# The layer weight of the heads: multiplied on VectorE ahead of the residual, instead of on GpSimd

**Profiler page.** The page is one execution under the profiler, slowest core; times in us unless marked ns, Lnnn a source line. Parts: engine busy times, 40 slices in busy tenths (PEclk is TensorE's granted clock), DMA queues, the critical chain, the costliest instruction groups (busy, mean ns, idle before and its releaser), DMA issues.

```text
span 515.7 us, 7880 instructions
## 1 busy us (share of the span) xinstructions
PE 385.0 (75%) x2512; PEld 280.2 (54%) x2512; DVE 428.3 (83%) x738; ACT 319.5 (62%) x529; POOL 90.3 (18%) x109
## 2 busy tenths in 40 slices
PE   1689788794989999752799998798985000499997
PEld 0468677684978888642444443343432000388886
DVE  4384959899798889896699999799999999968783
ACT  0224338682678579555733334499999699876840
POOL 2211320644063352644000000000000100000000
PEclk9999959597799799695799999999999555599999
DMA  7950302021222243302000000000000200004435
GB/s 207 351 167 2 111 13 97 28 83 43 82 83 84 83 125 86 121 1 81 0 2 0 0 0 0 1 0 0 0 0 1 81 0 1 0 15 150 137 108 163
DMA packets 29086, 32.31 MB, mean 63 GB/s; under 512 B 1496, under 2 KB 27736, under 8 KB 28032
## 3 DMA queue, kind: packets, MB, share of 16 engines
q1 hardware_dynamic: 28528, 31.43, 19.1%
q10 hardware_dynamic: 528, 0.52, 0.3%
HBM read 23.49 MB, written 8.45 MB: 62 GB/s over the span
## 4 chain that ended last, share of the span: by engine, by line
DVE 30%; PE 29%; issue 22%; ACT 12%; DMA 2%; POOL 2%; DVEq 1%; ACTq 1%; SPq 0%; POOLq 0%
PE psum L1012 11%; DVE arena L1422 5%; PE psum L902 4%; PE psum L915 4%; PE psum L892 3%; ACT arena L687 3%; ACT arena L659 3%; ACT arena L697 2%; DVE arena L1138 2%; ACT arena L611 2%; DVE arena L1252 2%; DVE arena L1206 2%; PE psum L858 2%; PE psum L869 1%; DVE arena L1318 1%
## 5 line engine op out<-in xcount | busy, mean ns | idle before, releaser
L987 PE MATMUL psum<-arena 128*128 x576 | 127.4, 382 | 12.5 <-ACT arena L659 8.9
L1012 PE MATMUL psum<-arena 128*128 128x256 f16 x576 | 65.7, 277 | 53.0 <-ACT arena L758 52.3
L987 PEld LDWEIGHTS psum<-arena 128*128 128x128 f16 x576 | 56.7, 98 | 82.9 <-issue 18.6
L1012 PEld LDWEIGHTS psum<-arena 128*128 128x128 f16 x576 | 56.6, 100 | 62.3 <-issue 52.7
L659 ACT ACTIVATE arena<-psum 128x1024 f32 (+1 forms) x48 | 48.8, 1017 | 41.3 <-PE psum L987 41.3
L611 ACT ACTIVATE arena<-arena 128x64 f32<-128x64 f32 x128 | 44.1, 427 | 4.4 <-DVE arena L1285 4.0
L902 PE MATMUL psum<-arena 128*128 128x65 f32 x256 | 37.4, 295 | 8.6 <-DVE arena L1206 8.6
L588 ACT ACTIVATE arena<-arena 128x128 f32<-128x128 f32 x128 | 39.9, 388 | 5.2 <-POOL arena L442 5.1
L902 PEld LDWEIGHTS psum<-arena 128*128 128x128 f32 x256 | 35.2, 213 | 9.9 <-DVE arena L1206 9.9
L496 POOL PARTITION_ALL_REDUCE arena<-arena x4 | 2.7, 680 | 198.4 <-DVE arena L1516 76.8
L915 PE MATMUL psum<-arena 128*128 128x130 f32 x192 | 33.2, 326 | 0.6 <-DVE arena L1219 0.5
(11 more groups left out here) (164 smaller groups left out, 741.6 us busy)
## 6 DMA issues: line engine op xcount, KB each, us to landing
arena<-m_rows SPq DMA_DIRECT2D x8, 1024.0 KB, 4.8
arena<-in_ctx SPq DMA_DIRECT2D x32, 128.0 KB, 2.9
h_rows<-arena SPq DMA_DIRECT2D x8, 512.0 KB, 3.5
arena<-h_rows SPq DMA_DIRECT2D x8, 512.0 KB, 4.7
out_y<-arena SPq DMA_DIRECT2D x7, 512.0 KB, 3.2
arena<-in_x SPq DMA_DIRECT2D x1, 2048.0 KB, 13.9
arena<-in_x SPq DMA_DIRECT2D x1, 1024.0 KB, 6.0
arena<-in_L_ffn_w_gate SPq DMA_DIRECT2D x1, 768.0 KB, 7.8
```

Of the source, the lines that this page charges most:

```text
L987: last = nc.tensor.matmul(psum[:, m, :], wT[:, wp, k, m * P:(m + 1) * P], xs[:, xp, k, ds(tb * S, S)], start=n == 0, stop=n == 3 * KH - 1)
L1012: last = nc.tensor.matmul(psum[:, 2 * p + c // 2, (c % 2) * H:(c % 2 + 1) * H], os_[:, 2 * p + op, t * S + c * P:t * S + (c + 1) * P], wdT ...
```

**Old kernel.**

| what | value |
|---|---|
| median of 3 runs | 519.0 us (518.77 to 519.95) |
| the profiled execution: its own time | 517.57 us |
| its span in the trace | 515.7 us |
| PE busy | 385.0 us (75%) |
| VectorE (DVE) busy | 428.3 us (83%), 738 instructions |
| ScalarE (ACT) busy | 319.5 us (62%) |
| GpSimd (POOL) busy | 90.3 us (18%), 109 instructions |
| mean granted TensorE clock | 0.87 |

**Computes.**

```
x = x + xattn(layernorm(x), ctx, ctx, gates, ln_weight)
    # hst = (qk * D / normalizer) @ v, per head
    # hn  = (hst - mean) / sqrt(var + 1e-5)
    # hn  = hn * (1 + ln_weight)            <- the layer weight of the heads
x = x + ffn(layernorm(x), w_gate, w_up, w_down)
```

**Patch.** GpSimd's four multiplications of a row (128x256 each) are taken out. VectorE multiplies two chunks at a time (128x512) by the layer weight, read by a broadcast access, directly ahead of the residual add of the same two chunks, which waits for it. The residual now waits for ScalarE's heads instead of for GpSimd.

```diff
-            def scale_heads(r, c):
-                if r is None:
-                    return
-                need(pool, f"heads_out{c}", r.b + 1)
-                v = cen[r.par][:, c, :]
-                pool.tensor_tensor(out=v, in0=v, in1=lnw, op=ALU.mult).then_inc(s[f"scaled{c}"], 1)
...
                 mask(at(3), 1)
-                scale_heads(at(5), 1)
-                scale_heads(at(5), 0)
                 mask(at(3), 2)
                 mask(at(3), 3)
-                scale_heads(at(5), 3)
-                scale_heads(at(5), 2)
                 norm_rstd(at(4))
...
             def residual(r, i):
                 if r is None:
                     return
-                need(dve, f"scaled{2 * i}", r.b + 1)
-                need(dve, f"scaled{2 * i + 1}", r.b + 1)
+                need(dve, f"heads_out{2 * i}", r.b + 1)
+                need(dve, f"heads_out{2 * i + 1}", r.b + 1)
+                if r.b == 0 and i == 0:
+                    dve.wait_ge(s["lnw_ready"], 1)
+                pair = cen[r.par][:, 2 * i:2 * i + 2, :]
+                V.tensor_tensor(pair, pair, lnw.unsqueeze(1).to_broadcast([P, 2, H]), ALU.mult)\
+                    .then_inc(s[f"scaled{i}"], 1)
+                need(dve, f"scaled{i}", r.b + 1)
                 row = xh[:, r.b, 2 * i:2 * i + 2, :]
                 V.tensor_tensor(row, cen[r.par][:, 2 * i:2 * i + 2, :], row, ALU.add).then_inc(s[f"h_ready{i}"], 1)
```

More of the change, by code:

```diff
@@ L238, in attention_ffn @@
         m_in = [sem(f"m_in{p}") for p in range(2)]
-        for name in "ktr k_out qtr q_out ln1_out ln2_out h_ready x2tr x2_out".split():
+        for name in "ktr k_out qtr q_out ln1_out ln2_out scaled h_ready x2tr x2_out".split():
             for i in range(2):
                 s[f"{name}{i}"] = sem(f"{name}{i}")
-        for name in "dec_ready heads_out scaled".split():
+        for name in "dec_ready heads_out".split():
             for c in range(NC):
```

**Effect.** The edit saved 0.63% of the run time.

| | before | changed |
|---|---|---|
| median of 20 runs | 520.29 us (516.99 to 523.75) | 517.1 us (512.81 to 520.7) |
| ratio | 1 | 0.9937, 95% interval 0.991 to 0.9965 |
| profiled execution, its span | 517.57 us, 515.7 us | 516.93 us, 515.1 us |
| VectorE busy | 428.3 us | 431.8 us |
| GpSimd busy | 90.3 us | 66.5 us |

The kernel is faster by 0.63%, some 3.2 us by the medians. Single executions of one kernel differ by up to 8 us (512.81 to 520.7), and the profiled execution of before lay 2.7 us under its median, so the pair of traces shows 0.6 us of the difference only. The traces tell durations and waits; sizes of whole effects are taken from the medians and ratios, and these too are uncertain: by the interval the gain is 1.8 to 4.7 us, and a difference between two kernels of the experiments is good to some 2 or 3 us.

What follows compares the result with a forecast made beforehand. VectorE and TensorE were taken to set the pace in turn. From 519.0 us, 1.5 us for overlapped steps and 1.3 us for the tail were added and 1.6 us for collisions subtracted: 520.2 us, range 518.0 to 522.8 us.

Steps and rivals of the forecast that it cites:

- the price of the collisions: GpSimd's 32 scalings removed, VectorE's tiny norm instructions on the chain run undisturbed: 1.6 us back over all steps, an estimate.
- the hand-off: In the tail, VectorE's waits for GpSimd go: 0.73 us at the norm factors, 0.63 us at the last pair.
- the tail: After the overlapped steps, less idle time for the added multiplies: 1.3 us added.
- What the multiplications cost alone: 16 residual-shaped multiplies on VectorE, two a step: 1.45 us a step with handoffs, 11.6 us in all.
- How much of them the idle time takes: VectorE's waits for TensorE, 1.65 us a step, take most of the added multiplies, but not evenly.
- the overlapped steps: Six steps where the scan comes a few tenths late: 0.25 us each, 1.5 us added.
- two tiny instructions in one step: VectorE norm instructions during GpSimd's scalings: 0.54 and 0.57 us, about 0.2 us undisturbed, so 0.7 us in that step.
- strongest way to the other side: Six steps' idle time takes the multiplies whole, collisions return 2.5 us: 517.8 us; faster by over 0.2% had chance 0.17.

**Why the prediction was wrong.**

The forecast was 520.2 us from 519.0, a little slower. The kernel became faster, 517.1 us against 520.3, ratio 0.9937, below the forecast range that began at 518.0. The step that failed is the price of the collisions, 1.6 us in the forecast and 5.5 us in the runs; a smaller term, the hand-off outside the tail, was missing.

The main cause is the end of collisions between the two engines. GpSimd's multiplications of 128x256 held up VectorE instructions whose operands lie in SBUF. With 32 such multiplications put back on scratch memory, nothing waiting for them, the changed kernel took 522.6 us instead of 517.1. With 32 small powers in their place, which held GpSimd's queue for 23.1 us against 21.8, it stayed at 517.1. So it was neither the queue nor the hand-off, but the work itself: 5.5 us by the medians, 6.8 by the ratios, with an uncertainty of some 2 us. That about pays for the multiplications on VectorE. The gain of 3.2 us over it is the size of the 3.1 us that lie between the kernel before and one with GpSimd's multiplications on scratch memory and none on VectorE; part of these is the hand-off.

Point by point:

- What the multiplications cost alone: right. 679 ns each was measured, where the add's 681 ns had been taken.
- How much of them the idle time takes: not settled. The forecast left 2.8 us of 11.6 on the chain, 1.5 in the overlapped steps and 1.3 in the tail, where it had already taken off a wait for GpSimd. With the multiplication left out of the changed kernel the time was 511.2 us, 5.9 us less, but with an uncertainty of almost 3 us. The traces of these two kernels have the attention end 2.6 us apart, 1.7 of it in the tail, and the untouched feed-forward network differs by another 2.3 us. Against the kernel before, the tail became 1.0 us longer, for the 1.3 forecast. So the forecast may have credited the idle time with too much, which the times suggest, or with about the right amount, which the traces do.
- What comes back from collisions: this is the step that turned the sign, for 5.5 in place of 1.6 us in the forecast's own sum gives 516.3 us. The forecast read two tiny instructions in one step, 0.7 us, and scaled them to 1.6 us. The experiment gives 5.5 us beside VectorE's multiplications and 6.4 us without them. Summed over all groups of VectorE's attention part, existing instructions were 7.2 us shorter in the changed kernel's trace: the query normalisation 1.1 us (530 to 494 ns each), the four norm instructions of 16 elements 2.7 us, the first weighted keys 0.6 us (494 to 415 ns), the one-time split of the weights 0.8 us (2059 to 1803 ns), and many more by tenths. Products with an operand in PSUM (684 and 685 ns) and statistics (283 and 284 ns) didn't change. Part of it is indirect: without the scalings between them, the masks were over before the norm in the step that the forecast had read.
- The hand-off: the forecast counted it in the tail alone. Scratch multiplications without any hand-off, and without VectorE's, gave 517.6 us; with the residual made to wait for them, 519.4; ratios 0.9941 and 0.999. By the medians about 2 us went with the wait, but the intervals overlap (0.9909 to 0.9974 and 0.9959 to 1.0022). Only 0.9 us can be seen as waiting, all in the tail; that the rest is the hand-off is likely, not shown.

The sum by the medians: 5.9 us added, 6.4 us of collisions gone, 3.1 us for the hand-off and whatever else sets the scratch memory apart, together 3.6 us faster; 3.2 us were measured. This sum is no proof, for the same few medians stand at both ends of it. What is independent is that the collisions measured beside VectorE's multiplications (5.5 us) and without them (6.4 us) agree. The forecast's strongest way to the other side named the collisions, at 2.5 us and 517.8 us in all, but put them at less than half of their size. That it came within 0.7 us of the measured 517.1 is luck: it started from 519.0 and not from 520.3, and had no hand-off beyond the tail.

The page "SBUF — State Buffer" of the Trainium skill (section "SBUF: two separate sides") says that the port pair shared by VectorE and GpSimd is an exclusive lock, taken by a VectorE instruction with two SBUF inputs against a GpSimd instruction that reads SBUF, or by one in a two-port mode. The sorting above agrees: two inputs in SBUF 494 to 415 ns, an input in PSUM 684 to 685 ns, before and after. The same section has the loser blocked until the other is done; a 0.17 us instruction that took 0.53 to 0.57 us beside GpSimd instructions of 0.6 us agrees with that. The section also has the lock held for the whole instruction, and one GpSimd instruction measured otherwise: during its power of 128x16, which lasts 2.90 us, VectorE instructions with two SBUF inputs took 0.41 us (128x256) and 0.69 us (128x512), as they do alone. Here the measurement decides.

**What to carry to other kernels.**

Moving work from GpSimd to a busier VectorE can pay even where it adds time to VectorE: price the GpSimd instruction by what it does to VectorE instructions around it, and sum that over every group of the same form, not over the one step that catches the eye (compare a form's shortest with its mean duration). A GpSimd instruction put back on scratch memory, and one as long that touches little, tell collision from queue in two runs. What idle time absorbs is hard to measure where single executions scatter by 8 us: of the added 11.6 us some 3 to 9 us stayed by the times of 20 and 6 runs, and 2.6 us by one pair of traces.

**What the runs showed of the hardware.**

- Duration on GpSimd alone doesn't say how it collides. Beside its power of 128x16, which lasts 2.90 us, VectorE instructions with two inputs in SBUF ran at full speed (128x256 in 0.41 us, 128x512 in 0.69 us, in the kernel whose scratch multiplications stood behind the power), while beside its multiplications of 128x256 a 128x512 add took 0.99 us in the same step.
- A tiny instruction is hit hardest in proportion: with the scratch multiplications among the masks, an instruction on 128x16 took 0.17 us clear of GpSimd and up to 0.55 us beside it, each of a chain of four in turn, so a burst of masks and multiplications of 2.4 us (191.79 to 194.18) stretched four of them to 2.02 us in all, where 0.7 us is their time alone.
- GpSimd's masks of 128x508 collide too, its small powers don't: with powers of 128x2 in the multiplications' place, two instructions on 128x16 took 0.62 and 0.57 us beside the masks and the next one 0.17 us inside a power.
